# A stencil, scores and a prefix softmax in one pass: every second pair's stencil added up by GpSimd, ScalarE and VectorE

## The edit

There are three parts.

1. *Seven pairs go aside* (`ASIDE`, pairs 3, 5, ... 15, one in each round from round 0 to round 6). TensorE has no stencil for them. SyncE loads such a pair's tiles twice more, shifted one row up and one row down, into `near` (four loads of 256 KB, two slots, in the space of a tensor of the long way). GpSimd adds the two copies into `sq` (`above_below`) where it added the square before. ScalarE writes cdia - zR x into `xps` (`factor_of_x`) and no longer makes the square of such a pair. VectorE multiplies `xps` by x in place, adds zY times `sq` in place, and adds `lr` into X1 (`evict_aside`): three instructions, each waiting for the one before by a semaphore.
2. *Masks, decision and z*. GpSimd finishes most of the masks and some counts; the rest goes into VectorE's first settings. `fasti` is made by four instructions that read PSUM directly, right behind the biases (`decision`); the rest of the flags (`types`) goes to the long way. The sums that they read lie in U, so the scores wait for nothing of it. v, b1 and the types are loaded from ScalarE's queue. The warming products read a zeroed piece of `outs`, not the identity, and there are 4, 5, 5 and 5 in place of 6, 8, 4 and 4.
3. *Matrices*. `tridiagonal(1)` stands behind the first two instructions of `first_pair`; `tridiagonal(2)` stands at the end of VectorE's round 2.

The diff, cut to the core:

```diff
-WARM = 6
+WARM = 4
+ASIDE = (3, 5, 7, 9, 11, 13, 15)
...
-        zall, col, total, tall = sps[:, 256:262], sps[:, 262:264], sps[:, 264:265], sps[:, 266:268]
+        zall, col, total, tall = sps[:, 256:262], sps[:, 262:264], U[:, 0, 0:1], U[:, 0, 1:3]
...
+                if p in ASIDE:
+                    m = aside(p)
+                    if m > 2:
+                        sp.wait_ge(s_ud, m - 2)
+                    for h, i in enumerate(tiles_of(p)):
+                        n, r = place(i)
+                        for q in range(2):
+                            at = r - 2 + 2 * q
+                            sp.dma_start(near[:, m % 2, q, h, :], x[n, at:at + P, :]).then_inc(s_near[m % 2], 16)
...
+            def factor_of_x(p):
+                n = kind(p)
+                act.wait_ge(s_ev, p)
+                act.wait_ge(s_tri, 2)
+                nc.scalar.activation(xps[:, :, :], xin[:, p % XS, :, :], ACT.Identity,
+                                     bias=cdia[:, n:n + 1], scale=nzR[:, n:n + 1]).then_inc(s_u, 1)
...
-            pair(3)
+            x_scaled(3)
             for k in range(KG):
-                pair(2 * k + 4)
+                if 2 * k + 3 in ASIDE:
+                    factor_of_x(2 * k + 3)
+                if 2 * k + 4 < PAIRS:
+                    x_scaled(2 * k + 4)
+                    squares(2 * k + 4)
...
-                    if 2 * k + 5 < PAIRS:
-                        x_squared(2 * k + 5)
-                        square_scaled(2 * k + 5)
...
+            def above_below(p):
+                m = aside(p)
+                pool.wait_ge(s_near[m % 2], near_loaded(p))
...
+                pool.tensor_tensor(sq[:, p % 3, :, :], near[:, m % 2, 0, :, :], near[:, m % 2, 1, :, :], ALU.add).then_inc(s_ud, 1)
...
+            def evict_aside(p):
+                m, n = aside(p), kind(p)
+                dve.wait_ge(s_u, m)
+                vec.tensor_tensor(xps[:, :, :], xps[:, :, :], xin[:, p % XS, :, :], ALU.mult).then_inc(s_ux, 1)
+                dve.wait_ge(s_ux, m)
+                dve.wait_ge(s_ud, m)
+                vec.scalar_tensor_tensor(out=xps[:, :, :], in0=sq[:, p % 3, :, :], scalar=z[:, 1, n:n + 1], in1=xps[:, :, :],
+                                         op0=ALU.mult, op1=ALU.add).then_inc(s_vert, 1)
+                dve.wait_ge(s_vert, m)
+                dve.wait_ge(s_lr, p)
+                vec.tensor_tensor(X1[:, 2 * p:2 * p + 2, :], xps[:, :, :], lr[:, p % 3, :, :], ALU.add).then_inc(s_ev, 1)
...
+            def decision():
+                vec.tensor_copy(tf[:, :], tall).then_inc(s_tok, 1)
+                link(vec.tensor_scalar(f[:, 0:1], tall[:, 0:1], 0.0, None, ALU.is_equal))
+                link(vec.tensor_scalar(f[:, 1:2], tall[:, 1:2], 0.0, f[:, 0:1], ALU.is_equal, ALU.mult))
+                vec.tensor_scalar(fasti[:, :], total, V_MAX, f[:, 1:2], ALU.is_le, ALU.mult).then_inc(s_fast, 1)
...
             tridiagonal(0)
-            tridiagonal(1)
             first_pair()
             columns()
             tokens()
-            masks()
+            evict(1)
             biases()
-            evict(1)
+            decision()
             evict(2)
             first_carries()
-            flags()
-            tridiagonal(2)
...
                 factors(k)
+                if k == 2:
+                    tridiagonal(2)
...
-                else:
-                    pe.wait_ge(s_bia, 2)
-                    pe.wait_ge(s_fast, 1)
...
-                if 2 * k + 3 < PAIRS - 1:
+                if 2 * k + 3 < PAIRS - 1 and 2 * k + 3 not in ASIDE:
                     stencil(2 * k + 3)
```

More of the change, by code:

```diff
@@ L103, in build @@
         ab = sb("ab", [P, 4, S])
+        near = ab[:, 0:2, :].rearrange("p s (q h d) -> p s q h d", q=2, h=2)
         mF = sb("mF", [P, R + FULL * R])
@@ L146, in build @@
         s_A = sem("s_A")
+        s_near = [sem(f"s_near_slot{k}") for k in range(2)]
+        s_u = sem("s_u")
+        s_ux = sem("s_ux")
+        s_ud = sem("s_ud")
+        s_vert = sem("s_vert")
         s_st0 = sem("s_st0")
@@ L211, in carried, with aside, inside @@
             return 0, i + 1 if i % 2 == 0 else i + GB - 1
+        def aside(p):
+            return sum(q <= p for q in ASIDE)
+        def inside(p):
+            return p + 1 - aside(p)
         def loads_of(p, h):
@@ L220, in loaded, with near_loaded @@
             return 16 * sum(loads_of(q, h) for q in range(p % XS, p + 1, XS))
+        def near_loaded(p):
+            return 16 * sum(5 if q < NB else 4 for q in ASIDE if q <= p and (aside(q) - aside(p)) % 2 == 0)
         def stored(q):
@@ L307, in x_squared @@
                 w = len(tiles_of(p))
[L308 to L311, removed]
+                if p - 3 in ASIDE:
+                    act.wait_ge(s_vert, aside(p - 3))
                 to = sq[:, p % 3, 0:w, :]
@@ L375, in carry, with squares @@
                 nc.scalar.activation(X1[at:at + 1, to, :], bank(j)[0:1, :], ACT.Copy).then_inc(s_cz, 1)
[L377 to L381, removed]
+            def squares(p):
+                x_squared(p)
+                square_scaled(p)
             x_scaled(0)
@@ L484, in _ @@
                                         pattern=[[1, P]], channel_multiplier=-1))
[L485 to L494, removed]
+            link(pool.memset(maskT[0:HALF, 1, HALF:P], 0.0))
+            link(pool.tensor_copy(triC[:, :, :], maskT[:, :, :]))
+            link(pool.memset(triC[0:1, :, 1:P], 0.0))
+            link(pool.memset(triC[HALF:HALF + 1, 1, HALF + 1:P], 0.0))
+            link(pool.tensor_copy(maskT[:, 0, 0:1], scl[:, 0:1]))
+            link(pool.memset(maskT[0:1, 0, 0:1], 1.0))
+            pool.nop().then_inc(s_msk, 1)
             def sums(k):
@@ L532, in settings @@
             def settings():
+                vec.memset(outs[:, 0, 0:P], 0.0).then_inc(s_zero, 1)
                 vec.memset(ident[:, :], 0.0).then_inc(s_set, 1)
@@ L586, in first_pair @@
                                               in1=tps[:, :, 2:D], op0=ALU.mult, op1=ALU.add))
+                tridiagonal(1)
                 dve.wait_ge(s_A, 1)
@@ L828, in _ @@
                 ending()
+                types()
                 for n in range(NB):
@@ L919, in warm @@
                 for _ in range(count):
-                    mm(hps[:, 0:P], one[:, 0:1].to_broadcast([P, P]), ident[:, :], start=True, stop=True)
+                    mm(hps[:, 0:P], one[:, 0:1].to_broadcast([P, P]), outs[:, 0, 0:P], start=True, stop=True)
             pe.wait_ge(s_one, 2)
-            pe.wait_ge(s_con, 1)
+            pe.wait_ge(s_zero, 1)
             warm(WARM)
```

97 lines of the change are left out of this document (52 added, 45 removed).

## What the kernel has to compute

```python
# step 1, a five-point stencil with reflected borders and a logistic term; zX, zY, zR: one number per sequence
lap_x = left + right - 2.0 * y        # neighbours in the same row
lap_y = above + below - 2.0 * y       # neighbours in the same column
x = x + zX * lap_x + zY * lap_y + zR * y * (1.0 - y)

# step 2, a masked softmax over positions, its average added
scores = tanh(x @ W1 + b1) @ v                      # (2, 2048)
mask   = prefix (l <= j), postfix or cloze, by the sequence's type
p      = softmax(where(mask, scores, -1e30))
x = x + (p @ x) / count(mask)
```

## The kernel as it stood

| | |
|---|---|
| median of 3 runs | 148.71 us (148.37 to 148.75) |
| the profiled execution, its own time | 147.63 us |
| its span, first to last instruction | 145.9 us |
| TensorE busy | 125.6 us (86%) |
| VectorE busy | 87.4 us (60%) |
| ScalarE busy | 90.5 us (62%) |
| GpSimd busy | 74.0 us (51%) |
| DMA | 17.31 MB, mean 119 GB/s |

### One profiled run, no edit

One profiled execution on the slowest core, in us unless ns is written; L12 is line 12 of the kernel. 1 busy time (PEld: TensorE's weight loads), 2 busy tenths in 40 slices (PEclk: granted clock), 3 DMA queues, 4 the chain that ended last, 5 costly groups with the idle time before them and its releaser, 6 DMA issues.

```text
span 145.9 us, 1832 instructions
## 1 busy us (share of the span) xinstructions
PE 125.6 (86%) x494; PEld 74.7 (51%) x494; DVE 87.4 (60%) x158; ACT 90.5 (62%) x140; POOL 74.0 (51%) x82
## 2 busy tenths in 40 slices
PE   2999519970099999999999999999999999999970
PEld 2967416440095456547455754565474557565510
DVE  3279980899942155908563773659085637908871
ACT  4099507996029589849947993897499144423340
POOL 5247920999611966755795577567558401001000
PEclk9999955998557999999999999999999999999997
DMA  3973400403000434634562564442204302322554
GB/s 95 290 262 124 164 0 7 144 26 117 0 0 0 146 125 159 188 101 144 157 243 40 204 210 147 137 151 90 92 4 140 118 28 74 120 95 71 191 183 160
DMA packets 9828, 17.31 MB, mean 119 GB/s; under 512 B 1042, under 2 KB 1556, under 8 KB 9816
## 3 DMA queue, kind: packets, MB, share of 16 engines
q1 hardware_dynamic: 9810, 17.18, 36.4%
q10 hardware_dynamic: 6, 0.00, 0.0%
HBM read 8.79 MB, written 8.39 MB: 118 GB/s over the span
## 4 chain that ended last, share of the span: by engine, by line
PE 78%; DVE 17%; issue 1%; POOL 1%; ACT 0%; POOLq 0%; DVEq 0%
PE xps L847 18%; PE U L915 18%; PE hps L865 17%; PE tps L855 10%; PE sps L884 5%; PE hps L920 4%; DVE allow L625 3%; DVE X L598 2%; DVE cslope L627 2%; DVE triC L549 1%; DVE onesC L556 1%; PE xps L915 1%; PE sps L897 1%; DVE t L622 1%; DVE t L620 1%
## 5 line engine op out<-in xcount | busy, mean ns | idle before, releaser
L598 DVE TENSOR_TENSOR X<-xps,lr 128x1024 f32<-128x1024 f32 (+1 forms) x16 | 19.0, 1190 | 39.1 <-PE xps L847 39.1
L468 POOL TENSOR_TENSOR lr<-lr,sq 128x1024 f32<-128x1024 f32 (+1 forms) x16 | 36.5, 2283 | 10.5 <-ACT sq L320 9.0
L847 PE MATMUL xps<-xin,tri 128*128 128x512 f32 x66 | 32.9, 620 | 0.0
L461 POOL TENSOR_TENSOR lr<-xs 128x1020 f32<-128x1020 f32 (+1 forms) x16 | 29.3, 1834 | 0.0
L865 PE MATMUL hps<-x1T,W1s 128*128 128x512 f32 x64 | 29.3, 600 | 0.0
L915 PE MATMUL U<-X,M 128*128 128x512 f32 x60 | 28.6, 596 | 0.0
L328 ACT ACTIVATE x1T<-tps 128x512 f32<-128x512 f32 x33 | 18.2, 594 | 12.7 <-PE tps L855 12.6
L855 PE MATMUL tps<-ident,X 128*128 128x128 f32 x132 | 19.3, 293 | 4.8 <-DVE X L598 4.8
L648 DVE COPY X<-U 1x512 f32<-1x512 f32 x28 | 18.8, 672 | 7.5 <-PE U L915 7.5
L677 DVE SCALAR_TENSOR_TENSOR outs<-U,fac,X 128x512 f32<-128x512 f32 x30 | 21.9, 731 | 0.7 <-ACT X L375 0.6
L855 PEld LDWEIGHTS tps<-ident,X 128*128 128x128 f32 x132 | 16.8, 155 | 9.2 <-DVE X L598 5.0
(11 more groups left out here) (111 smaller groups left out, 93.4 us busy)
## 6 DMA issues: line engine op xcount, KB each, us to landing
out<-outs SPq DMA_DIRECT2D x32, 252.0 KB
xin<-in_x SPq DMA_DIRECT2D x30, 256.0 KB, 2.9
xin<-in_x SPq DMA_DIRECT2D x2, 252.0 KB
W1s<-in_L_cond_W SPq DMA_DIRECT2D x1, 256.0 KB, 4.5
xin<-in_x SPq DMA_DIRECT2D x2, 66.0 KB
out<-outs SPq DMA_DIRECT2D x2, 64.0 KB
xin<-in_x SPq DMA_DIRECT2D x6, 2.0 KB
zrow<-in_condB_zX ACTq DMA_DIRECT2D x1, 0.0 KB
```

Source lines behind the costliest of these rows:

```text
L461: pool.tensor_tensor(to[:, :, 1:D - 1], src[:, :, 0:D - 2], src[:, :, 2:D], ALU.add).then_inc(s_lr, 1)
L468: pool.tensor_tensor(to, to, sq[:, p % 3, 0:w, :], ALU.add).then_inc(s_loc, 1)
L598: vec.tensor_tensor(X1[:, 2 * p:2 * p + w, :], xps[:, 0:w, :], lr[:, p % 3, 0:w, :], ALU.add).then_inc(s_ev, 1)
L847: last = mm(xps[:, h, :], tri[:, n, :], xin[:, p % XS, h, :], start=True, stop=True)
```

## Timing with the edit

Faster: a run takes 12.4% less time than it did.

The changed kernel takes 130.44 us (median of 4 runs, 129.22 to 132.11) beside 148.54 us for the kernel before on the same chip, a ratio of 0.876 (95% interval 0.868 to 0.884). Ratios here leave out runs more than 1.5% above the fastest of their kernel, one of these four (132.11 us); the median of the other three is 129.84 us. The forecast was 127.5 us with a range of 122.5 to 134.0: right in sign and inside the range, and the median is 2.9 us above the forecast. The profiled execution took 131.05 us at a span of 129.3, where the sum had 124.8 of span. The 4.5 us between them are what has to be explained; the other three executions had spans of 127.5, 128.1 and 130.4, so not each of them has all of it.

What follows compares the result with a forecast made beforehand. TensorE's own work was taken to bound the middle rounds. 32.8 + 79.2 - 10.3 + 3.2 + 19.9 = 124.8 us of span; 1.7 around it gives 126.5, and 1.1 to the median about 127.5 us, range 122.5 to 134.0.

Steps and rivals of the forecast that it cites:

- the sum: Whole kernel: start 32.8, rounds 79.2 less 10.3, third matrix 3.2, tail 19.9 make 124.8 us of span.
- The round: Middle rounds: without the odd pair's stencil on TensorE, 1.72 us, a round falls from 13.34 to 11.62 us.
- The longer way: Middle round, even pair's stencil through VectorE, ScalarE, GpSimd to the sums: ends at 22.57, lengths due 22.90, 0.33 us left.
- Rival 1: Middle rounds: GpSimd's queue sets the round, 12.4 to 13.34 us, costing 4.8 to 10.3; 131 to 138 us; chance 0.19.
- Rival 3: Odd pairs: VectorE's new instructions wait for GpSimd too, 6.3 us a round with the eviction; 158 us; chance 0.03.
- The third matrix: Round 3: its two VectorE instructions, all in SBUF, meet GpSimd's additions and delay the aside instructions by 3.2 us.
- Rival 2: TensorE's clock falls behind waits of 3 us; one fall gives 129.7 us, two 132; chance 0.17.
- The start: Prologue: the W1 product that stood at 46.82 comes at 32.8 us, 14.0 us gained, between 13.0 and 15.5.
- z's part: Prologue: z comes at most 2.2 us earlier through earlier warming passes; 0.7 us of it was taken as gain.
- the collision that I charged against it: Prologue: the second matrix on VectorE and GpSimd's left-right addition get in each other's way, 1.5 us given back.
- The wait in the start: Prologue: TensorE waits some 3 us for sums(0), from the end of a stencil near 29.
- Wrong if: Signs: middle round over 12.2 us, new VectorE instructions over 1.4, clock below full after 35, second W1 round outside 31–35.

Runs made afterwards that it cites:

- the eleven products: Eleven products of 128 columns that nobody reads put on TensorE behind scores(3), in round 3's wait, against the changed kernel: 127.62 us.

## Looking back

### Why the prediction was right, and where it was not

**The round: right, to 0.01 us.** Forecast 11.62, measured 11.62. VectorE's three instructions were put at 3.8 us and take 1.22 + 1.29 + 1.22 = 3.73, ScalarE's factor 1.21 for 1.12, GpSimd's new addition 2.40 for 2.34; ScalarE 9.23 for 9.5, GpSimd 9.11 for 9.19, DMA 254 GB/s for 273. The longer way with 0.33 us of slack held: in the round that starts at 75.44 the sums end at 86.02 and the lengths start at 86.56. Rival 1 came in round 1 alone (below): the middle rounds with the sums moved out of the way are no shorter (11.63). Rival 3 did not come: the 21 new instructions take 1.22, 1.29 and 1.22 us in the mean, with GpSimd busy for four fifths of a round, and only once, in the start, did L650 wait 0.85 us for GpSimd's result. That agrees with the rule quoted from the Trainium skill ("SBUF — State Buffer", section "SBUF: two separate sides"), and so do the two instructions of the third matrix, all in SBUF: 1.80 and 2.54 us beside GpSimd's additions, 0.27 and 0.35 without.

**The third matrix: right in mechanism and size, short of a consequence.** The wait was forecast at 3.2 us and is 3.16; the second instruction didn't slip into the gap between two GpSimd instructions.

**The clock: the term that failed.** The sum priced that wait at its own length. Rival 2 had the clock fall behind it, with a chance of 0.17, since the earlier trace rows showed falls only behind 4.7 and 8.3 us. It fell behind 3.16 us, and behind 2.03 us in the start. Of round 3's loss the clock is 3.15 us in the profiled execution and 3.0 by the eleven products; the rival's prices of 1.7 and 2.6 came from shorter stretches and were a little low. The Trainium skill's sentence on bursts behind a gap ("TensorE: Matmul & The Clock Gate", section "HAM oscillation — how this bites in real kernels") agrees with these rows: 0.50 from 67.59 on.

**The start: right to 0.4 us, by other steps.** 32.8 was forecast and 33.23 measured, the addition of pair 2 at 16.2 and 16.56, and the wait for `fasti` is gone. But z's part was mis-sized: it is covered by pair 1's load (0.25 us for 1.20), and the collision that I charged against it didn't happen, the second matrix being just done when GpSimd began. The two errors cancel, and that is luck. The wait in the start was named for sums(0), some 3 us; TensorE waited 0.34 us for them, because it had already waited 2.03 us for tanh(0), behind ScalarE's squares, and then worked at half clock:

```profile
PE sps L945 <- ACT hT L375: 2.0, 1, 2.0
```

**Round 1: a consequence of the start.** The way from an even pair's stencil to the end of the sums was worked out as 22.57 - 9.56 = 13.0 us. In a middle round it begins 2.06 us before the next W1 product; in the start the stencil of pair 4 ends at 32.47, 0.76 us before it. 32.47 + 13.0 + 0.34 = 45.8, and the W1 product stands at 45.88. The forecast had this stencil end near 29; from there the same step gives 42.3, before the 44.4 at which the product was due, and no loss. So the 0.9 us come from the stencil's late end, behind the wait for tanh(0) and the half clock, and not from the way itself. In the kernel with the third matrix between two waits it ended at 31.56, and round 1 took 11.63 us.

**The forecast as a whole.** "Wrong if" named a clock below full after 35 us and a middle round above 12.2 us; the first came true, the second only in rounds 1 and 3. So by its own sign the forecast was wrong on the clock. Rival 2 priced one fall at 129.7 us and two at 132; two came, and 130.44 was measured. The fall in the start cost less than its price, since TensorE had to wait for the sums behind it anyway: it shows in the 0.9 us of round 1. The profiled execution is 0.6 us above the median of its runs, where the forecast put it 1.1 below; so the miss is 4.5 us there and 2.9 in the medians.

### What to carry to other kernels

When a wait of TensorE is added to a sum, price the work behind it at half clock too: here a wait of 3.16 us cost as much again, and unread products in it gave that back; one of 2.03 us in the start had half clock behind it as well, though other waits covered most of its cost. Instructions of VectorE with all operands in SBUF belong where GpSimd stands still: two small ones, moved by one output, were worth 5.3 us of the median. And a chain that fits the steady round has to be laid once at the first round too, from where a wait or a low clock in the start can put its beginning.

### What the runs showed of the hardware

The clock's fall is not the same from run to run of one kernel. With the third matrix between two waits, four runs had mean clocks of 0.965 to 0.986 and took 125.1 to 123.9 us; with the idle stretch in the start filled, four runs were within 0.15 us at 0.99 to 1.0, and four more within 0.62 at 0.989 to 0.999. The place of the fall differs too: with the same program on TensorE up to there, the stretch from 25.5 to 27.1 us has a granted clock of 0.62 in the changed kernel and of 1.00 with the third matrix between two waits, where the next one (27.1 to 29.0) has 0.51; with that matrix early the clock is full until 29.90. Behind the 2.03 us the changed kernel had a mean of 0.53 for 7.0 us, in which TensorE was busy for 6.88.

VectorE's wait for GpSimd doesn't go by size. In the changed kernel a cast of two numbers (L673) began inside an addition of GpSimd and ended with it, at 14.4 us:

```profile
12.05 2.37 POOL L505 TENSOR_TENSOR lr<-lr,sq 128x1024 f32<-128x1024 f32 x1 [1.03 <-ACT sq L350]
12.66 1.78 DVE L673 CAST tfrow<-ti 1x2 f32<-1x2 int32 x1
```

The same cast took 0.15 us in the kernel before (L609, at 14.68), where one GpSimd instruction ended and the next began. Nor does every VectorE instruction in SBUF wait: there a copy of 128x1 (L553) took 0.15 us at 17.48, inside the addition from 16.88 to 19.22.
